# Turning a chunk's rows on ScalarE ahead of VectorE's product in the softmax passes of a graph network kernel

### What is the reference?

```python
e = leaky_relu(el[src] + er[dst], 0.2)             # gat: one logit an edge and head
emax = segment_max(e, dst)
ee = exp(e - emax[dst])
denom = segment_sum(ee, dst)
agg = segment_sum(feat[src] * (ee / denom[dst])[:, :, None], dst)
# gatv2: logits = sum_d leaky_relu(fsrc[src] + fdst[dst]) * attn[d];  messages fsrc[src] * a
# agnn:  logits = beta * sum_d x_norm[dst] * x_norm[src];             messages x[src] * w
```

### Which lines change?

In the softmax passes ScalarE waits for a chunk's rows, copies their 32 features, turned, into the place of the last head in `z`, and signals `rows_flipped`; this stands ahead of the exponential in its order. VectorE's product then reads that copy and writes `z` in the same order, with the weight repeated across the features; the last head is multiplied in place. The summing passes only keep the new counter in step.

```diff
@@ ScalarE, softmax_pass
                     def step(k, b, t0):
-                        gathered[b].up(SLOT * (L - PE_COLS[name]))
+                        act.wait_ge(rows_in[b], gathered[b].up(SLOT * (L - PE_COLS[name])))
+                        act.wait_ge(half_taken, taken.up(2))
+                        r = rows[0:NP, b, 0:L * width].rearrange("p (t w) -> p t w", w=width)
+                        at = (heads - 1) * HG
+                        nc.scalar.activation(z[b][:, at:at + D, :], r[:, :, 0:D].rearrange("p t f -> p f t"),
+                                             ACT.Copy).then_inc(rows_flipped, 1)
                         apply(ACT.Exp, rw[:, b, :, 0:heads, :])
@@ ScalarE, sum_pass
                         act.wait_ge(rows_filled, filled.up())
+                        taken.up(2)
@@ VectorE, softmax_pass
                         w = rw[:, b, 1, 0:heads, :]
+                        vec.wait_ge(rows_flipped, flipped.up())
+                        flat = zh[:, heads - 1, 0:D, :]
                         for h in range(heads):
-                            ins = vec.tensor_tensor(zh[:, h, 0:D, :].rearrange("p f t -> p t f"), over(w[:, h, :], D),
-                                                    r[:, :, 0:D], ALU.mult)
+                            ins = vec.tensor_tensor(zh[:, h, 0:D, :], flat, w[:, h, :].unsqueeze(1)
+                                                    .broadcast_to([NP, D, L]), ALU.mult)
                         ins.then_inc(rows_used, 1)
```

More of the change, by code:

```diff
@@ L283, in gnn_kernel @@
         rows_turned = sem("rows_turned")
+        rows_flipped = sem("rows_flipped")
         scan_stored = [sem("scan_stored0"), sem("scan_stored1")]
@@ L904, in _ @@
                 gathered = [Count(), Count()]
-                filled = Count()
+                filled, taken = Count(), Count()
                 def turn_rows(k, b, C, z):
@@ L935, in softmax_pass @@
                     chunks(act, [(arg, 2), (value, 2), (scanned, 2), (stored[0], SLOT), (stored[1], SLOT),
-                                 (gathered[0], None), (gathered[1], None)], step)
+                                 (gathered[0], None), (gathered[1], None), (taken, 4)], step)
                     apply(ACT.Exp, cross[:, 0:heads * NP + heads])
@@ L956, in sum_pass @@
                     chunks(act, [(arg, 2), (value, 2), (scanned, 2), (stored[0], SLOT), (stored[1], SLOT),
-                                 (gathered[0], None), (gathered[1], None), (filled, 2)], step)
+                                 (gathered[0], None), (gathered[1], None), (filled, 2), (taken, 4)], step)
                 def layer_norm():
@@ L1377, in softmax_pass @@
                     chunks(vec, [(gathered[0], None), (gathered[1], None), (own, None), (act_n, 2),
-                                 (kept, 2), (used, 2), (scanned, 2)] + HOT_COUNTS, step)
+                                 (kept, 2), (used, 2), (flipped, 2), (scanned, 2)] + HOT_COUNTS, step)
                     for h in range(heads):
@@ L1493, in layer_norm @@
                         settle()
-                used, kept = Count(), Count()
+                used, kept, flipped = Count(), Count(), Count()
                 tabD = tab[:, :, :].rearrange("p j c -> p (j c)")[0:NP, 0:J * D].rearrange("p (j c) -> p j c", c=D)
```

### What did one profiled run look like?

How to read it: one execution, slowest core, us unless ns; L and a number is a source line. 1 busy time by engine, 2 the same in 40 slices (tenths; PEclk the granted TensorE clock), 3 DMA queues, 4 the chain that set the end, 5 groups by cost and what they waited for, 6 DMA issues and landing times.

```text
span 2871.4 us, 52037 instructions
## 1 busy us (share of the span) xinstructions
PE 1930.3 (67%) x19915; PEld 1673.4 (58%) x19915; DVE 1900.1 (66%) x4887; ACT 527.7 (18%) x583; POOL 1980.3 (69%) x1825
## 2 busy tenths in 40 slices
PE   2466665449993699842888833378877887269890
PEld 2466665249993699832888811245544554269890
DVE  7599999336562565525888841377777776588885
ACT  0144444112221122210111122000000000011112
POOL 6788886327776677748788830488888886648884
PEclk7788888559996899956999955699999999689995
DMA  6133333112221222213222213211111111313221
GB/s 225 45 98 95 100 98 106 57 32 69 64 68 28 61 69 65 55 23 132 48 58 59 50 38 133 80 46 47 46 47 47 46 47 37 139 37 70 63 49 25
DMA packets 104645, 194.01 MB, mean 68 GB/s; under 512 B 52441, under 2 KB 71713, under 8 KB 100983
## 3 DMA queue, kind: packets, MB, share of 16 engines
q1 hardware_dynamic: 51528, 137.86, 12.9%
q0 software_dynamic: 53024, 54.88, 11.5%
HBM read 107.45 MB, written 85.19 MB: 67 GB/s over the span
## 4 chain that ended last, share of the span: by engine, by line
POOL 34%; issue 14%; DVE 7%; DMA 6%; PE 3%; ACT 1%; POOLq 0%; DVEq 0%; SPq 0%; ACTq 0%
POOL rows L596 15%; POOL edges_d L596 15%; DVE edges_d L1274 2%; DMA tab_y_dram<-edges_d 2%; PE ps L736 2%; POOL starts_dram L599 1%; DMA idx<-cell_dram 1%; POOL fence L682 1%; POOL agg L596 1%; DMA edges_d<-starts_dram 1%; PE ps L875 1%; DMA rows<-tab_cheb_dram,idx 1%; DVE bigT L1317 0%; ACT edges_d L1013 0%; DVE agg L1072 0%
## 5 line engine op out<-in xcount | busy, mean ns | idle before, releaser
L596 POOL DMA_INDIRECT edges_d<-tab_y_dram,idx x425 | 449.7, 1058 | 230.2 <-DMA idx<-cell_dram 113.5
L736 PE MATMUL ps<-nodes,edges_d 125*128 125x160 bf16 x7140 | 500.8, 234 | 101.9 <-DVE edges_d L1072 92.7
L736 PEld LDWEIGHTS ps<-nodes,edges_d 125*128 125x128 bf16 x7140 | 497.8, 98 | 104.9 <-DVE edges_d L1072 93.1
L736 PE MATMUL ps<-nodes,aggn 125*128 125x180 bf16 (+2 forms) x3372 | 376.1, 244 | 200.6 <-DVE rows L1098 200.5
L781 PE MATMUL ps<-edges_d,scan 125*125 125x480 bf16 x1700 | 386.6, 389 | 147.8 <-DVE edges_d L1688 147.8
L596 POOL DMA_INDIRECT rows<-tab_cheb_dram,idx x374 | 409.8, 1096 | 108.8 <-issue 105.7
L736 PE MATMUL ps<-nodes,agg 125*128 125x180 bf16 (+2 forms) x3564 | 337.8, 244 | 166.9 <-DVE rows L1098 101.4
L781 PEld LDWEIGHTS ps<-edges_d,scan 125*125 125x125 bf16 x1700 | 240.9, 144 | 294.0 <-DVE edges_d L1688 120.1
L736 PEld LDWEIGHTS ps<-nodes,aggn 125*128 125x128 bf16 x3372 | 278.0, 101 | 206.3 <-issue 129.0
L1098 DVE COPY_PREDICATED rows<-picks,ps 125x192 f32<-125x192 uint16 (+4 forms) x850 | 342.1, 404 | 84.3 <-issue 22.9
L736 PEld LDWEIGHTS ps<-nodes,agg 125*128 125x128 bf16 x3564 | 285.3, 101 | 171.8 <-DVE rows L1098 78.1
(11 more groups left out here) (320 smaller groups left out, 2808.4 us busy)
## 6 DMA issues: line engine op xcount, KB each, us to landing
src<-srcT_dram SPq DMA_DIRECT2D x68, 427.2 KB
scan_dram<-scan SPq DMA_DIRECT2D x17, 1700.0 KB
scan_dram<-scan SPq DMA_DIRECT2D x34, 425.0 KB
tab_y_dram<-edges_d SPq DMA_DIRECT2D x5, 2812.5 KB
scanD_dram<-scan SPq DMA_DIRECT2D x34, 400.0 KB
edges_d<-starts_dram SPq DMA_DIRECT2D x2, 3408.0 KB, 20.0
starts_dram<-scan SPq DMA_DIRECT2D x2, 3400.0 KB
edges_d<-tab_y_dram,idx POOLq DMA_INDIRECT x425, 2.6
```

The lines of the kernel that those rows point to most:

```text
L596: pool.indirect_dma_start(o, None, table, bass.IndirectOffsetOnAxis(index, 0)).then_inc(s, SLOT)
L736: ins = pe.matmul(columns_ps[:, i, 0:PICKS * w], hots_[b][lot][:, i * NP:i * NP + P], parts_[:, part, at:at + PICKS * w], start=(lot == 0 ...
```

### How long did it take before?

| what | value |
|---|---|
| median of three runs | 2,873.62 us |
| profiled execution | 2,873.24 us, span 2,871.4 us |
| PE (TensorE) busy | 1,930.3 us, 67% |
| DVE (VectorE) busy | 1,900.1 us, 66% |
| ACT (ScalarE) busy | 527.7 us, 18% |
| POOL (GpSimd) busy | 1,980.3 us, 69% |

### Faster or slower?

Change in run time: -2.5%.

The changed kernel took 2,802.39 us (median of four runs, 2,795.74 to 2,805.10) beside 2,872.44 us before (median of four): a ratio of 0.975, 95% interval 0.9728 to 0.9772.

The account below looks back on a forecast made before the run. The prediction took GpSimd to pace two softmax passes and stand close behind VectorE in the first. Of 79 us saved on VectorE, 27 us in the first pass and 13 in the others made 40: 2,834 us, range 2,810 to 2,858.

Parts of the forecast that it names:

- The product's time: VectorE's product in the softmax passes: 1.756 us a head with the strided write, expected 0.978 with operands side by side.
- what four of them save: First softmax pass, VectorE's products: about 0.78 us a head, 3.1 us a chunk, 53 us over 17 chunks.
- ScalarE's turn hidden: ScalarE's added turn of 1.6 us a chunk runs beside VectorE's logits and was expected to be hidden.
- GpSimd must keep up: First softmax pass: GpSimd, nearly full, lets a chunk fall by about 1.6 us instead of 3.1, 27 us in all.
- The relief of the two other passes: Second and third softmax passes: a shorter product relieves contention on GpSimd, about 0.4 us a chunk, 13 us together.
- The strongest way to slower: Denser product holds GpSimd up more; 595 gathers lengthen by 0.05 us each, 30 us, giving 2,904 us; chance of slower 0.03.

### Why was the prediction wrong: held gathers were taken for GpSimd's own work?

The direction was right and the size was not: 70 us (2,872.44 to 2,802.39, ratio 0.975, interval 0.9728 to 0.9772) where 40 were forecast. The work goes in chunks of 25 edges a partition, 17 to a pass; the first softmax pass is `gat` with four products a chunk, the two others are `gatv2` and `agnn` with one.

The main cause of the gain is that VectorE's product, with both sides in one order, takes 0.99 us in place of 1.75. That shortens VectorE's own work in the first pass, which that work paces (44.4 us), and it shortens the time for which a gather on GpSimd is held up by VectorE in the two others, which GpSimd paces (12.9 and 14.8 us). The untouched stretch between those two took 3.3 us more, which is less than the runs of the changed kernel lie apart (9.4 us).

**The product's time: right; what four of them save: somewhat too large.** The forecast took 0.978 us from a product of the same size; 0.986 and 0.994 were measured. From it the forecast made 3.1 us a chunk and 53 us for the first pass, four times 0.78 us. Four products in a row take less than four times one, before and after, since their records overlap. The timeline of the first pass, before and then after:

```profile
408.43 6.43 DVE L1358 TENSOR_TENSOR edges_d<-rw,rows 125x800 f32<-125x800 f32 x4 [0.44 <-ACT rw L897]
```

```profile
373.91 3.70 DVE L1367 TENSOR_TENSOR edges_d<-edges_d,rw 125x800 f32<-125x800 f32 x4 [0.53 <-ACT rw L898]
```

That is 2.73 us a chunk, 46 us over 17 chunks, and not 53.

**ScalarE's turn hidden: right.** It took 1.74 us in the first pass. VectorE's wait for the exponential ahead of the product grew over all three passes from 19.4 to 24.0 us, 2.5 us of it in the first (in total, times, longest; before, then after):

```profile
DVE edges_d L1358 <- ACT rw L897: 8.7, 17, 1.8
```

```profile
DVE edges_d L1367 <- ACT rw L898: 11.2, 17, 2.0
```

The 46 us less these 2.5 are the 44 that the first pass gained. The turn was also necessary: with VectorE reading the rows strided instead, the product took 1.60 to 1.70 us and the kernel 2,876.49 us in its one run.

**"GpSimd must keep up" in the first pass: the step that failed, 27 us where 44.4 came.** GpSimd had looked full, 189 of 190 us with its gaps, so the forecast took only part of that for contention and let 1.6 us of a chunk's 3.1 through; the chunk fell by 2.58 (23.74 to 21.16). GpSimd was full of waiting: its mean gather in this pass was 1.44 us where a free one takes 0.94, and fell to 1.25 us with the change alone. That waiting was no floor. With two of 13 gathers a chunk left out of the kernel before, the pass did not move (23.67 us a chunk): VectorE paced it. With the product reading strided instead (1.70 us), the mean gather was 1.26 us as well, and the pass still took 23.80. With 0.91 us of one-input work put back behind every product of the changed kernel, it went to 24.48.

**The relief of the two other passes: the mechanism was right, the term was mis-sized, 13 us where 27.7 came.** The forecast drew a line through GpSimd's mean time against VectorE's busy share, which gave 0.4 us a chunk; 0.81 and 0.92 were measured. The busy share is the wrong measure, since it does not tell which instruction holds. With one-input work (a `tensor_reduce`) of 0.91 us behind every product, product and reduce together took longer than the old product, and neither pass moved (16.90 and 15.74 us a chunk against 17.00 and 15.75). With two-input work of 0.92 us `agnn` went back to 16.49 (16.67 before); `gatv2` stayed at 16.92, which was not expected. Counted by the VectorE instruction that runs when a gather begins, the product held 1.18 us a chunk of `gatv2` before and 0.55 after, and 0.70 and nothing in `agnn`: there a free gather with its gap takes 1.24 us, and the product of 0.99 us found room between two starts. The rest of the 0.9 is mostly less holding by VectorE's scans behind the product (1.26 to 1.03 and 1.26 to 0.93 a chunk); why the gathers fall on the scans in another way was not tried.

**The strongest way to slower** had the denser product hold GpSimd up more, 30 us in all. It holds less: gathers that began in it took 2.12 us in `gatv2` on average before and 1.49 after. A gather is held to the end of one instruction, and that end now comes sooner.

### What carries over to other kernels?

An engine whose records fill a stretch may be waiting inside them. Sort its instructions by what ran on the other engine when they began, and compare the shortest with the mean (here 0.94 and 1.44 us) before its busy time is taken as a floor. Where GpSimd issues the transfers that set the pace, ask which VectorE instructions hold them, and shorten those: in the two passes that GpSimd paced, VectorE's load by itself did not count. Work of the same length as a one-input reduce held nothing, but a one-input `TENSOR_SCALAR` did hold, so each form has to be looked up in the trace. Where VectorE sets the pace, one turn on an idle engine (1.74 us) can spare it a strided access in several instructions (2.73 us a chunk in four).

### What did the runs show of the hardware?

- A gather issued by GpSimd took 0.94 us beside nothing or beside a one-input reduce. Begun inside a long two-input VectorE instruction it ended a fixed time after that instruction: 0.67 to 0.68 us after the strided product, 0.82 after the dense one, 0.75 after a scan (medians).
- A one-input `TENSOR_SCALAR` from fp16 to bf16 held gathers too: one begun 0.16 us into such an instruction of 0.67 us took 1.32 us and ended 0.81 us after its end.
- A gather that began just ahead of a product, or with it, was not held: with the one-input reduce put in, one begun at 2702.11 beside a product begun at 2702.10 took 0.94 us. Of those begun 0.03 to 0.05 us after a product of 0.99 us some were not held (0.94 us at 0.039) and some were (1.76 us at 0.045).
- A product of 125x800 fp32 elements took 0.99 us with all sides in one order, 1.60 to 1.70 with one input read strided, and 1.74 to 1.76 with the output written strided.
